# Moments of the second norm beside the rebuilt pairs, four pairs ahead of the first depthwise step, rims on ScalarE

**Profile.** How to read it: one execution, slowest core, us unless ns; L and a number is a source line. 1 busy time by engine, 2 the same in 40 slices (tenths; PEclk the granted TensorE clock), 3 DMA queues, 4 the chain that set the end, 5 groups by cost and what they waited for, 6 DMA issues and landing times.

```text
span 723.1 us, 16656 instructions; the slowest of 8 cores (714.1 to 723.1 us)
## 1 busy us (share of the span) xinstructions
PE 623.4 (86%) x7237; PEld 346.8 (48%) x7237; DVE 471.0 (65%) x726; ACT 352.9 (49%) x483; POOL 178.6 (25%) x126
## 2 busy tenths in 40 slices
PE   0444878989899998889977969989999998999994
PEld 0423854765434444434434864847634444444441
DVE  3789682625558999874668874526367999913333
ACT  0457451212217776766645752212225677685553
POOL 1441113222003553410310402232002635420000
PEclk9965999999889999999999999999979999999998
DMA  8800010004154432703525230003154532103333
GB/s 240 288 3 1 3 61 1 3 2 119 56 160 119 138 108 58 239 14 116 175 76 215 68 110 2 3 1 99 44 153 134 147 107 57 40 1 117 116 117 116
DMA packets 28410, 65.56 MB, mean 91 GB/s; under 512 B 5898, under 2 KB 14130, under 8 KB 26930
## 3 DMA queue, kind: packets, MB, share of 16 engines
q1 hardware_dynamic: 27760, 64.35, 28.6%
q10 hardware_dynamic: 578, 0.15, 0.1%
HBM read 35.82 MB, written 17.83 MB: 74 GB/s over the span
## 4 chain that ended last, share of the span: by engine, by line
PE 55%; DVE 31%; ACT 5%; issue 4%; DMA 4%; POOL 0%; DVEq 0%; ACTq 0%
PE banks L1374 14%; DVE banks L968 8%; PE banks L1227 8%; PE banks L1347 8%; PE banks L1262 7%; DVE feat L996 4%; PE banks L1269 3%; PE banks L1276 3%; DVE bn_s L764 3%; PE banks L1316 2%; DVE pad L930 2%; PE banks L1243 2%; PE banks L1315 2%; DMA pad<-x 2%; DVE feat L905 2%
## 5 line engine op out<-in xcount | busy, mean ns | idle before, releaser
L1374 PE MATMUL banks<-pix,w 128*128 128x512 f16 x768 | 172.3, 385 | 1.5 <-ACT work L605 1.0
L1347 PE MATMUL banks<-pad,diag 64*64 64x512 f16 x624 | 143.1, 383 | 2.5 <-DMA att<-pad 2.5
L1349 PE MATMUL banks<-att,diag 64*64 64x512 f16 x624 | 143.2, 383 | 0.0
L1351 PE MATMUL banks<-att,diag 64*64 64x512 f16 x624 | 143.2, 383 | 0.0
L1353 PE MATMUL banks<-pad,diag 64*64 64x512 f16 x624 | 143.2, 383 | 0.0
L1374 PEld LDWEIGHTS banks<-pix,w 128*128 128x128 f16 x768 | 75.6, 100 | 93.3 <-issue 6.5
L518 POOL TENSOR_TENSOR pix<-work,pix 128x1024 f16<-128x1024 f32 x32 | 68.2, 2132 | 143.4 <-ACT pix L613 143.4
L968 DVE SCALAR_TENSOR_TENSOR banks<-feat,small,banks 128x1024 f32<-128x1024 f32 (+1 forms) x80 | 101.6, 1272 | 1.4
L1347 PEld LDWEIGHTS banks<-pad,diag 64*64 64x64 f16 x624 | 65.1, 108 | 67.3 <-issue 10.2
L623 ACT ACTIVATE att<-banks,c,i 128x512 f32<-128x512 f32 x64 | 49.3, 776 | 61.9 <-PE banks L1374 46.8
L605 ACT ACTIVATE work<-banks,small 128x1024 f32<-128x1024 f32 x32 | 35.7, 1115 | 72.9 <-DVE banks L968 72.9
(11 more groups left out here) (202 smaller groups left out, 1091.1 us busy)
## 6 DMA issues: line engine op xcount, KB each, us to landing
stage<-x SPq DMA_DIRECT2D x32, 512.0 KB, 4.7
y<-feat SPq DMA_DIRECT2D x64, 256.0 KB, 2.2
att<-pad SPq DMA_DIRECT2D x128, 82.5 KB, 2.2
pad<-x SPq DMA_DIRECT2D x3, 2048.0 KB, 12.1
stage<-x SPq DMA_DIRECT2D x2, 2048.0 KB, 9.6
stage<-x SPq DMA_DIRECT2D x2, 1024.0 KB, 9.9
att<-x SPq DMA_DIRECT2D x1, 2048.0 KB, 24.2
feat<-x SPq DMA_DIRECT2D x1, 2048.0 KB, 22.4
```

What stands on the lines that cost most here:

```text
L1347: mm(out[1][0:H], diag[0:H, t % 2, ws, i, 0, :], img16[0:H, xs, r + HR:r + ROWS, dx:dx + WW], start=first, stop=end)
L1349: mm(out[1][H:P], diag[0:H, t % 2, ws, i, 1, :], swap[0:H, k_sw, xs, dy:dy + HR, dx:dx + WW], start=first, stop=end)
L1351: mm(out[0][0:H], diag[H:P, t % 2, ws, i, 1, :], swap[H:P, k_sw, xs, dy:dy + HR, dx:dx + WW], start=first, stop=end)
L1374: ins = mm(pw_ps[n], w16[:, t, ws, u * P:(u + 1) * P], hid[:, j, t, hs, :], start=(t == 0 and ws + hs == 0), stop=(t == T - 1 and ws == 1))
```

**Starting point.**

| what | us |
|---|---|
| median of 3 runs | 721.29 (720.96 to 724.06) |
| the profiled execution | 724.79 |
| its span, slowest core | 723.1 |
| its spans over the 8 cores | 714.1 to 723.1 |
| TensorE busy | 623.4 (86%) |
| VectorE busy | 471.0 (65%) |
| ScalarE busy | 352.9 (49%) |
| GpSimd busy | 178.6 (25%) |
| granted TensorE clock, 185 to 212 us | 0.75 of full |
| granted TensorE clock, 212 to 256 us | 1.00 of full |

**Reference program.**

```python
# layer 0, f = group norm of x, (512 channels, 4096 pixels) per image
for _ in range(3):
    attention = softmax(f^T b)            # over the 64 bases
    b = l2norm(f @ l1norm(attention))
x = x + b @ attention^T                   # rebuilt from the bases
# layer 1
h = relu(bn1(depthwise3x3(group_norm(x)) + dw_b));  h = prune(h, 4.0)
h = relu(bn2(pointwise(h) + pw_b));                 h = prune(h, 0.001)
x = x + h
```

**Patch.** The moments' matmuls are split: the cross moments run before the product of Gram matrix and bases, those with the bases after the first two pairs, and their banks move to 2 and 3. Two pairs are rebuilt before the moments and two behind; the fifth moves into step 0. The bases' high and low halves are made for the first 128 channels first, the rest apart. Of the warm matmuls only a run of 12 (of 14) ahead of step 0 is left. The rims are written by ScalarE after `image`. The diagonals of parts 2 and 3 are built one quarter a step by GpSimd. VectorE has two taps in steps 0 to 11 (before: three in the odd steps 5 to 11).

```diff
--- before.py
+++ after.py
@@ -40,9 +40,7 @@
 WARM_SPLIT = 3
-WARM_GRAM = 4
-WARM_RECON = 6
-WARM_IMAGE = 14
+WARM_IMAGE = 12
 ROWS = 16
@@ -79,7 +77,7 @@
-        return (1, 7) if n < NR or (n < (T - 1) * NR and n % 2 == 0) else (1, MID_TAP, 7)
+        return (1, 7) if n < (T - 1) * NR else (1, MID_TAP, 7)
@@ -93,8 +91,8 @@
-    PAIR_BANK = [(0, 2, 6, 0, 2)[q] if q < LEAD else 6 for q in range(NQ)]
-    PAIR_FREE = [q - 2 if 3 <= q <= LEAD else max(q, 0) if q > LEAD else 0 for q in range(NQ)]
+    PAIR_BANK = [(0, 6, 4, 2)[q] if q < NR else 6 for q in range(NQ)]
+    PAIR_FREE = [0 if q < NR else 2 if q == NR else q for q in range(NQ)]
     AHEAD = 5
@@ -239,8 +237,8 @@
         dw_ps = [banks[:, 2 * i:2 * i + 2, :].rearrange("p a (h w) -> p (a h) w", w=WW) for i in range(3)]
-        q_ps, gb_ps = banks[:, 1, 0:P], banks[:, 5, :]
-        mom_ps, gmom_ps = banks[:, 5, 0:3 * T], banks[:, 5, 64:64 + 3 * T]
+        q_ps, gb_ps = banks[:, 1, 0:P], banks[:, 2, :]
+        mom_ps, gmom_ps = banks[:, 3, 0:3 * T], banks[:, 3, 64:64 + 3 * T]
         up_ps = banks[:, 6, :]
@@ -483,15 +483,20 @@
                         pool.wait_ge(dwp_ok, nth(dwp_ok, b - 1, (T - 2 + t + 1) * NR))
-                    if t > 1:
+                    for i in range(4):
+                        diagonal_part(t, i)
+                def diagonal_part(t, i):
+                    s, w = i // 2, i % 2
+                    if t > 1 and i == 0:
                         pool.wait_ge(dwp_ok, nth(dwp_ok, b, (t - 1) * NR))
-                    for s in range(2):
-                        for w in range(2):
-                            ins = pool.tensor_tensor(diag[:, t % 2, s, :, w, :],
-                                                     fold[:, 0:H].unsqueeze(1).to_broadcast([P, NPE, H]),
-                                                     taps_hl[:, s, t, w, :].unsqueeze(2).to_broadcast([P, NPE, H]),
-                                                     ALU.mult)
-                    ins.then_inc(diag_ok, 1)
+                    ins = pool.tensor_tensor(diag[:, t % 2, s, :, w, :],
+                                             fold[:, 0:H].unsqueeze(1).to_broadcast([P, NPE, H]),
+                                             taps_hl[:, s, t, w, :].unsqueeze(2).to_broadcast([P, NPE, H]),
+                                             ALU.mult)
+                    if i == 3:
+                        ins.then_inc(diag_ok, 1)
@@ -512,11 +517,11 @@
                         n = t * NR + j
-                        if j == 0 and 0 < t < T - 1:
-                            diagonals(t + 1)
                         pool.wait_ge(hhi_ok, nth(hhi_ok, b, n + 1))
...
                                            hid[:, 2 * j:2 * j + 2, t, 0, :], ALU.subtract).then_inc(hlo_ok, 1)
+                        if NR // 2 <= n < NR // 2 + 2 * NR:
+                            diagonal_part(2 + (n - NR // 2) // NR, (n - NR // 2) % NR)
@@ -594,6 +599,17 @@
                                ACT.Identity, scale=s_c[:, t:t + 1]).then_inc(ihi_ok, 1)
+                if n == 0:
+                    act.wait_ge(c_rim, nth(c_rim, b, 3))
+                edge = rim_hl[:, t, :]
+                if j == 0:
+                    act.activation(flat16[:, :, 0:PW + 1], edge.unsqueeze(2).to_broadcast([P, 2, PW + 1]), ACT.Identity)
+                if j == NR - 1:
+                    act.activation(flat16[:, :, (HH + 1) * PW + 1:(HH + 2) * PW],
+                                   edge.unsqueeze(2).to_broadcast([P, 2, PW - 1]), ACT.Identity)
+                act.activation(seam16[:, :, top + 1:end + 1, :],
+                               edge.unsqueeze(2).unsqueeze(3).to_broadcast([P, 2, end - top, 2]),
+                               ACT.Identity).then_inc(rim_ok, 1)
@@ -649,6 +665,13 @@
+                def take_attn(g):
+                    act.wait_ge(tra_ok, nth(tra_ok, b, g + 1))
+                    act.activation(aT[:, g * GRP:(g + 1) * GRP, :],
+                                   tr_ps[g % 2].rearrange("p (i n) -> p i n", n=P),
+                                   ACT.Identity).then_inc(aTa_ok, 1)
@@ -690,13 +713,11 @@
-                        for g in range(2, NG):
-                            act.wait_ge(tra_ok, nth(tra_ok, b, g + 1))
-                            act.activation(aT[:, g * GRP:(g + 1) * GRP, :],
-                                           tr_ps[g % 2].rearrange("p (i n) -> p i n", n=P),
-                                           ACT.Identity).then_inc(aTa_ok, 1)
+                        take_attn(2)
                         act.wait_ge(base_ok, nth(base_ok, b, s + 1))
-                        act.activation(bT[:, 0, :], base, ACT.Identity).then_inc(bhi_ok, 1)
+                        act.activation(bT[:, 0, 0:P], base[:, 0:P], ACT.Identity).then_inc(bhi_ok, 1)
+                        act.activation(bT[:, 0, P:C], base[:, P:C], ACT.Identity).then_inc(bhi_rest, 1)
+                        take_attn(3)
@@ -894,7 +915,7 @@
                     dve.wait_ge(bhi_ok, nth(bhi_ok, b, s + 1))
-                    dve.tensor_tensor(bT[:, 1, :], base, bT[:, 0, :], ALU.subtract).then_inc(blo_ok, 1)
+                    dve.tensor_tensor(bT[:, 1, 0:P], base[:, 0:P], bT[:, 0, 0:P], ALU.subtract).then_inc(blo_ok, 1)
@@ -907,20 +928,27 @@
-            def params_c(b):
+            def rest_low(b):
+                dve.wait_ge(bhi_rest, nth(bhi_rest, b, 1))
+                dve.tensor_tensor(bT[:, 1, P:C], base[:, P:C], bT[:, 0, P:C], ALU.subtract).then_inc(blo_rest, 1)
+            def rims_c(b):
                 dve.wait_ge(c_pow, nth(c_pow, b, 1))
                 dve.tensor_tensor(rim, mean, s_c, ALU.mult).then_inc(c_rim, 1)
-                dve.tensor_tensor(tap_v, taps[:, :, 1:9:3], s_c.unsqueeze(2).to_broadcast([P, T, 3]), ALU.mult)
                 dve.wait_ge(c_rim, nth(c_rim, b, 1))
                 dve.tensor_copy(rim16, rim).then_inc(c_rim, 1)
+                dve.wait_ge(c_rim, nth(c_rim, b, 2))
+                dve.tensor_copy(rim_hl[:, :, 0], rim16)
+                dve.tensor_tensor(rim_hl[:, :, 1], rim, rim16, ALU.subtract).then_inc(c_rim, 1)
+            def params_c(b):
+                dve.tensor_tensor(c1n, tsum, rim, ALU.mult).then_inc(c_rim, 1)
+                dve.tensor_tensor(tap_v, taps[:, :, 1:9:3], s_c.unsqueeze(2).to_broadcast([P, T, 3]), ALU.mult)
                 dve.tensor_tensor(rim_v, taps[:, :, 1:9:6], rim.unsqueeze(2).to_broadcast([P, T, 2]), ALU.mult)
-                dve.tensor_tensor(c1n, tsum, rim, ALU.mult).then_inc(c_rim, 1)
-                dve.wait_ge(c_rim, nth(c_rim, b, 3))
-                dve.tensor_copy(rim_hl[:, :, 0], rim16)
-                dve.tensor_tensor(rim_hl[:, :, 1], rim, rim16, ALU.subtract)
-                dve.tensor_tensor(c1n, c1n, c1[:], ALU.add).then_inc(c_rim, 1)
                 dve.wait_ge(c_rim, nth(c_rim, b, 4))
-                dve.sem_inc(c_par, 1)
+                dve.tensor_tensor(c1n, c1n, c1[:], ALU.add).then_inc(c_par, 1)
@@ -933,28 +961,11 @@
-            def rim_c(b, n):
-                t, j = n // NR, n % NR
-                if n == 0:
-                    dve.wait_ge(c_par, nth(c_par, b, 1))
-                if t > 0:
-                    dve.wait_ge(dwp_ok, nth(dwp_ok, b, (t - 1) * NR + min(j + 2, NR)))
-                top, end = EDGE[j] + 1, EDGE[j + 1] + 1
-                edge = rim_hl[:, t, :]
-                if j == 0:
-                    dve.tensor_copy(flat16[:, :, 0:PW + 1], edge.unsqueeze(2).to_broadcast([P, 2, PW + 1]))
-                if j == NR - 1:
-                    dve.tensor_copy(flat16[:, :, (HH + 1) * PW + 1:(HH + 2) * PW],
-                                    edge.unsqueeze(2).to_broadcast([P, 2, PW - 1]))
-                dve.tensor_copy(seam16[:, :, top:end, :],
-                                edge.unsqueeze(2).unsqueeze(3).to_broadcast([P, 2, end - top, 2])).then_inc(rim_ok, 1)
...
                 dve.wait_ge(dwp_ok, nth(dwp_ok, b, n + 1))
-                if NR <= n + NR - 1 < T * NR:
-                    rim_c(b, n + NR - 1)
+                if n == 0:
+                    dve.wait_ge(c_par, nth(c_par, b, 1))
                 plane = feat[:, t].rearrange("p (h w) -> p h w", w=WW)
@@ -1025,18 +1036,16 @@
                 add_x(b, 0)
+                rest_low(b)
+                add_x(b, 1)
                 take_moments(b)
                 variance_c(b)
-                add_x(b, 1)
-                params_c(b)
-                rim_c(b, 0)
                 add_x(b, 2)
+                rims_c(b)
                 image_low(b, 0)
-                rim_c(b, 1)
                 add_x(b, 3)
                 image_low(b, 1)
-                rim_c(b, 2)
-                rim_c(b, 3)
+                params_c(b)
                 image_low(b, 2)
@@ -1287,17 +1296,22 @@
                 pe.wait_ge(gramc_ok, nth(gramc_ok, b, 1))
-                pe.wait_ge(aTa_ok, nth(aTa_ok, b, 2))
                 mm(gb_ps, gram, base, start=True, stop=True).then_inc(gb_ok, 1)
+            def cross_moments(b):
```

(41 more changed lines are left out.)

**Outcome.** The kernel now needs 3.0% less time.

| | us |
|---|---|
| before, median | 722.09 (720.96 to 724.06) |
| changed, median of 4 runs | 701.54 (698.95 to 720.36) |
| ratio to before | 0.9701, 95% interval 0.9659 to 0.9743 |
| predicted | 706.5 (700 to 713) |

The change makes the kernel 3.0% faster, some 21 us, where 14.6 us were forecast. The run at 720.36 us, like the one at 728.07 us further down, had a lower clock on the cores of one die and is left out of the ratio.

The account below looks back on a forecast made before the run. TensorE was taken to bound both the way to step 0 and the changed steps. Start 5.7, steps 0.9 and later lag 0.7 us sum to 7.3 us an image, 14.6 in all: 721.3 to 706.7 us; predicted 706.5, range 700 to 713.

Parts of the forecast that it names:

- TensorE's own queue sets step 0: Between last attention update and depthwise steps: TensorE does not idle but works through warm matmuls; step 0 begins at 209.0 us.
- that start: Ahead of the depthwise steps: step 0 counted from 209.0 to 203.3 us, a gain of 5.7 us an image.
- The price of 2 us: In step 0: the half clock probably lasts until about 205 us, costing that step about 2 us.
- The four pairs: Ahead of step 0: four pairs rebuilt by near 196 us, estimated by the order of work.
- the twelve warm matmuls: Between the four pairs and step 0: twelve at half speed, 5.2 us, with step 0 beginning near 201 us.
- The steps: Depthwise steps: TensorE sets the pace, 86 us of work and 1.5 us of waits, 87.5 for 88.4 us, gaining 0.9 us.
- ScalarE's rims: In the depthwise steps: the rims added to ScalarE fit in its idle time in a step.
- The later gain: At the end of the steps: VectorE's shorter lag gives perhaps 0.7 us more an image.
- The way to end slower: First four steps: fewer warm matmuls leave the clock at half, 5.9 us more each, near 739 us; chance of slower 0.03.

Follow-up runs that it names:

- the one at 728.07 us: One run of the changed kernel with the third tap of odd steps 5 to 11 back on VectorE; that kernel's median was 704.76 us.
- the early start alone: Changed kernel with the steps of before (taps, rims of parts 1 to 3 on VectorE, diagonals in one burst): 707.33 us, ratio 0.9812.
- the new steps alone: Kernel before with two VectorE taps in steps 0 to 11, rims of parts 1 to 3 on ScalarE, diagonals one quarter a step: 713.30 us, ratio 0.9869.

**Why the prediction was right in kind and some 6 us short.**

**The main cause** is the shorter way from the last attention update to step 0. The mean over the cores from the product of Gram matrix and bases to step 0 fell from 21.9 to 14.4 us in the first image and from 21.4 to 13.9 us in the second, 15.0 us of the 21 us. With the early start alone, and the steps left as they were, the kernel took 707.3 us for 721.9 us; with the new steps alone 713.3 us for 722.7 us.

Most of that is work taken off TensorE. Where the half clock cost the same, 3.3 to 3.4 us, the stage took 20.9 us before (granted clock 0.84) and 14.3 us in the changed kernel (0.76), 6.6 us less. Estimated from the trace: 18 warm matmuls at 0.22 us are 3.9 us, the fifth pair is 1.3 us, and the cross moments, now ahead of the product, are 1.05 us. The last 1 us or so of the 7.5 us is a half clock that was shorter in the mean: it cost 4.7 and 4.0 us in the two images before, and 3.4 and 3.0 us in the changed kernel (length of the stage times what the granted clock lacks to 1).

**That TensorE's own queue sets step 0** was right. When 16 of the dropped warm matmuls were put back, step 0 came 2.8 and 3.2 us later and the time rose from 701.5 to 708.7 us. Without the remaining 12 the wait for the swapped copies ends last and step 0 comes 13 us after the product, so the change is within 1.4 us of what the data allow.

**The term that was mis-sized is that start: 5.7 us an image was forecast, and 7.5 us were measured.** The prediction held the half clock to last until 205 us as before, and took 2 us off for it. It had read this from the slowest core of before, where the half clock lasted from 192.1 to 205.4 us; on that of the changed kernel it lasted from 188.8 to about 196.2 us, and step 0 ran at full clock. It began 6.9 us behind the start of the product in both; no run tells why it was shorter. Besides, that core's 23.8 us stood at the long end of the 16 such stages of before, which took 20.8 to 23.8 us; between the two slowest cores alone the stage shrank by 9.4 us. The price of 2 us is real where the half clock does reach the steps: without any warm matmuls ahead of step 0 they took 2.1 and 2.3 us longer. The four pairs also stood sooner than estimated, 9.6 us after the product for 10.8 us, and the twelve warm matmuls took 4.8 us for 5.2 us.

**A gain that the sum left out:** the product itself begins 1.5 us sooner in the first image (181.2 for 182.7 us, mean). The change takes a wait for ScalarE's copy of the attention off it, which in the trace of before left TensorE idle 1.67 us right ahead of it. With the early start alone it came at 181.4 us, with the new steps alone at 182.7 us.

**The steps** were forecast to go from 88.4 to 87.5 us and took 87.2 us. The forecast had 86 us of work and 1.5 us of waits; measured were 87.2 us of work and no wait. It took the first image for both; the second had 89.1 us before, so 3.1 us were gained for 1.8 us. It put all that 88.4 us held beyond TensorE's work, 6.4 us, down to lag behind VectorE. That is only part of it: TensorE idled 3.6 us there in the mean, and on most cores the granted clock was 0.98, a cost of about 1.8 us; no core of the changed kernel had either. That VectorE's third tap held the steps up is borne out: with it back on VectorE in four odd steps an image the kernel took 704.8 us, though TensorE had 2.6 us less to do per image, and TensorE idled 3.0 us again in the mean, on the slowest core 2.7 of 3.6 us of it behind those steps. The gain looks small because the fifth pair moved into step 0: the new steps without it took 86.0 and 85.8 us.

**ScalarE's rims** fit in its idle time, as said: it was busy 62.9 us of the 87.2 us of the steps. They bought little. With rims and diagonals as before the kernel took 702.7 us, within the interval of the whole change.

**The later gain** was put at 0.7 us an image for VectorE's shorter lag at the end of the steps; the last pointwise stage took 82.7 us for 83.4 us.

**The way to end slower**, a half clock through the first four steps for want of warm matmuls, did not come. Even with all of them gone ahead of step 0, the full clock was back 17.2 us after the product, for about 14.4 us in the changed kernel, and so within step 0.

The Trainium skill, "GPSIMD Engine Reference", section "1. Specifications", says that GpSimd shares its memory interfaces with VectorE, and names VectorE's instructions with two inputs from SBUF among those that contend. By that rule diagonals spread over the steps would slow `image_low`. The trace agrees: its mean over 1024 elements is 1459 ns after and 1310 ns before, and one beside a part of the diagonals took 1.91 us for 1.28 us. In the changed steps TensorE is busy throughout, so it costs nothing.

**What to carry to other kernels.**

Warm matmuls stand in the same queue as the work: count them on the path, and try a run that only fills the wait for the data against none at all. Where two engines are near each other in a stage (VectorE was busy 80.4 us of 88.4 us here), moving an operation from one to the other pays only as far as the other's own work, here TensorE's 87.2 us. Work moved into a later stage, like the fifth pair, is a price there even if it leaves the critical way here; put it in both terms of the sum. And read the length of a stage whose clock changes from all cores: one core can show the longest half clock of all.

**What the runs showed of the hardware.**

The same program reached step 0 at three distinct times in the second image of one profiled execution, and the clock tells them apart. The windows of product to step 0 on core 0, core 2 and core 1 of the changed kernel:

```profile
496.70:509.50 12.80, 12.54 (x53) 5.26 (x53) 9.80 (x21) 5.13 (x9) 1.01 (x1) 0.87 0.34 103
```

```profile
496.00:510.30 14.30, 14.04 (x49) 5.51 (x49) 11.25 (x26) 6.75 (x12) 1.02 (x1) 0.76 0.38 100
```

```profile
500.70:516.40 15.70, 15.44 (x53) 6.52 (x55) 11.11 (x26) 6.66 (x12) 1.01 (x1) 0.67 0.34 93
```

TensorE is busy all but 0.26 us in each, and the mean granted clock is 0.87, 0.76 or 0.67 of full. The kernel before shows the same three steps: 20.9 us at 0.84, 22.2 us at 0.77 and 23.8 us at 0.71. So up to 3 us of a core's time in such a stage depends on how long the half clock lasts, and no change of the program is behind that.

The clock fell with TensorE busy. On the slowest cores of four programs (before, changed, 16 warm matmuls put back, none ahead of step 0) it went to half in the first image 6.8 to 6.9 us after the product began, 0.3 to 1.5 us behind a run of fp32 matmuls of one column, with no idle time over 0.26 us between. On core 1 of the changed kernel, second image, it fell inside that run, some 5 us after the product began, and this is the core with the 15.7 us.
